# A windowed-attention block on one core: the loop over four bands written out as 133 straight steps

### Which function is being tuned?

```python
h1 = n1_w * arcsinh(h) + n1_b
qkv = h1 @ qkv_w + qkv_b                    # 8 heads of 32
# each pixel attends to its 3 x 3 neighbourhood, clipped at the border
scores = einsum('bijnd,bijmnd->bijnm', q * 32 ** -0.5, nb_k)
attn = softmax(scores, axis=-1)
out = einsum('bijnm,bijmnd->bijnd', attn, nb_v).reshape(B, H, W, C)
h = h + out @ proj_w + proj_b
h2 = n2_w * arcsinh(h) + n2_b
return h + gelu(h2 @ mlp_w1 + mlp_b1, approximate=False) @ mlp_w2 + mlp_b2
```

### What was edited?

The function that runs an engine's steps loses its loop. The same function `step` is now called 133 times with a constant for t, from -3 to 129, on every engine. Each wait value, each address and each test for a band's existence is then a constant when the program is built. Steps, their order and the work in them stay the same.

```diff
         def run(eng, step):
 
 
-            for t in range(-3, XT):
-                step(t, t % XT)
-            with eng.Fori(0, BANDS // XT - 2) as i:
-                for n in range(XT):
-                    step(i * XT + (XT + n), n)
-            for t in range(BANDS - XT, BANDS + 2):
+            for t in range(-3, BANDS + 2):
                 step(t, t % XT)
```

### What does the profiler show before the change?

How to read it: one execution, slowest core, us unless ns; L and a number is a source line. 1 busy time by engine, 2 the same in 40 slices (tenths; PEclk the granted TensorE clock), 3 DMA queues, 4 the chain that set the end, 5 groups by cost and what they waited for, 6 DMA issues and landing times.

```text
span 4903.5 us, 149526 instructions
## 1 busy us (share of the span) xinstructions
PE 4361.5 (89%) x53320; PEld 3118.8 (64%) x53320; DVE 3743.8 (76%) x7717; ACT 3345.0 (68%) x4865; POOL 4044.6 (82%) x5498
## 2 busy tenths in 40 slices
PE   3899899999999989999999989989999998999997
PEld 2666666666666666666666666666666666666665
DVE  4777777877777777778777778777777777787784
ACT  2676677777677666767767667676776767677674
POOL 1788888888888888888888888888888888888885
PEclk9999999999999999999999999999999999999998
DMA  3454444444444444444445444444544444454441
GB/s 79 127 130 121 124 127 127 125 127 125 123 130 126 122 125 126 126 124 130 125 122 130 121 127 126 125 124 123 131 126 122 129 123 124 122 131 125 121 124 54
DMA packets 593557, 600.50 MB, mean 122 GB/s; under 512 B 76558, under 2 KB 540560, under 8 KB 590352
## 3 DMA queue, kind: packets, MB, share of 16 engines
q1 hardware_dynamic: 592912, 591.32, 46.2%
HBM read 197.69 MB, written 135.40 MB: 68 GB/s over the span
## 4 chain that ended last, share of the span: by engine, by line
POOL 47%; issue 32%; PE 15%; ACT 3%; POOLq 1%; DVE 1%; SPq 1%; DMA 0%; ACTq 0%; DVEq 0%
PE ps L384 15%; POOL p_lo L1055 9%; POOL b_lo L1074 8%; POOL g_lo L1084 7%; POOL g_hi L1082 6%; POOL k_win L1102 5%; POOL gate L1049 5%; POOL b_hi L1072 3%; POOL k_win L1112 2%; ACT p_hi L991 2%; POOL k_win L1121 1%; ACT L1000 1%; POOLq L1052 0%; ACT prob L990 0%; POOL a_lo L1064 0%
## 5 line engine op out<-in xcount | busy, mean ns | idle before, releaser
L1055 POOL TENSOR_TENSOR p_lo<-prob,p_hi 100x512 f16<-100x512 f32 x1024 | 1347.4, 1330 | 272.7 <-ACT p_hi L991 272.7
L990 ACT ACTIVATE prob<-ps 100x512 f32<-100x512 f32 x1024 | 615.7, 601 | 960.8 <-PE ps L384 959.7
L818 DVE TENSOR_REDUCE ps<-ps 128x8 f32<-128x800 f32 x512 | 510.5, 997 | 280.4 <-PE ps L384 280.4
L1049 POOL TENSOR_TENSOR gate<-gate_in 1x1 f32<-1x1 f32 x894 | 285.9, 320 | 492.2 <-DVE ln_u L744 434.3
L849 DVE TENSOR_TENSOR o_norm<-ps,recip 64x128 f32<-64x128 f32 x2048 | 591.4, 289 | 52.1
L1084 POOL TENSOR_TENSOR g_lo<-g,g_hi 128x512 f16<-128x512 f32 x512 | 591.9, 1156 | 41.0
L991 ACT ACTIVATE p_hi<-ps 100x512 f16<-100x512 f32 x1024 | 617.7, 603 | 0.0
L384 PEld LDWEIGHTS ps<-v_win,p_hi 100*128 100x128 f16 x8192 | 483.8, 98 | 181.5 <-issue 16.0
L384 PE MATMUL ps<-w_hi,g_hi 128*128 128x256 f16 x2048 | 560.8, 274 | 0.0
L384 PE MATMUL ps<-w_lo,g_hi 128*128 128x256 f16 x2048 | 560.7, 274 | 0.0
L384 PE MATMUL ps<-w_hi,g_lo 128*128 128x256 f16 x2048 | 560.6, 274 | 0.0
(11 more groups left out here) (105 smaller groups left out, 12397.6 us busy)
## 6 DMA issues: line engine op xcount, KB each, us to landing
keys<-k_win SPq DMA_DIRECT2D x1536, 100.0 KB, 2.2
v_win<-v_rows SPq DMA_DIRECT2D x1024, 101.6 KB
queries<-q_nat SPq DMA_DIRECT2D x1536, 64.0 KB
v_rows<-v_nat SPq DMA_DIRECT2D x256, 260.0 KB, 4.5
xin<-in_x_dram SPq DMA_DIRECT2D x128, 512.0 KB, 4.0
out_dram<-y SPq DMA_DIRECT2D x256, 256.0 KB, 2.7
queries<-in_query_mask_dram SPq DMA_DIRECT2D x128, 160.0 KB
keys<-in_mlp_w_dram SPq DMA_DIRECT2D x2, 512.0 KB, 6.2
```

Of the source, the lines that this page charges most:

```text
L818: v.tensor_reduce(maxima_of_pair(), ps[:, B_S:B_S + 2, 0:PAIRS * NK].rearrange("p n (a k) -> p n a k", k=NK), AX.X, ALU.max).then_inc(max3 ...
L990: act.activation(prob[b][0:NK], ps[0:NK, B_ST + b, :], ACT.Exp, scale=INV * INV).then_inc(prob_ready, 1)
L1049: pool.tensor_tensor(gate[:, n:n + 1], gate_in[:], gate_in[:], ALU.add)
L1055: pool.tensor_tensor(p_lo[b][0:NK], prob[b][0:NK], p_hi[b][0:NK], ALU.subtract).then_inc(p_lo_ready, 1)
```

### What were the times without the change?

| | |
|---|---|
| time, median of 3 | 4895.31 us (4894.92 to 4899.79) |
| the profiled execution's own time | 4905.26 us |
| its span | 4903.5 us |
| instructions | 149526 |
| PE, matmuls busy | 4361.5 us (89%) |
| PEld, weight loads busy | 3118.8 us (64%) |
| DVE busy | 3743.8 us (76%) |
| ACT busy | 3345.0 us (68%) |
| POOL busy | 4044.6 us (82%) |
| the chain that ended last | POOL 47%, issue 32%, PE 15%, ACT 3% |
| queue q8, instructions | 475 packets, 7.78 MB |

### Did it help?

The edit saved 2.6% of the run time.

| | before | after |
|---|---|---|
| median | 4895.11 us (4894.11 to 4899.79) | 4765.95 us (4764.23 to 4769.13) |
| ratio | | 0.9735, 95% interval 0.9718 to 0.9752 |
| own time of the profiled execution | 4905.26 us | 4764.23 us |
| its span | 4903.5 us | 4762.4 us |

A forecast was written before the change was run, and what follows sets the result against it. The prediction took a PE, ScalarE, GpSimd cycle of about 36.04 us a step as the limit, plus some 4.7 us a pass at the branch. Removing 30 x (148.84 - 144.16) = 140 us from 4895.3 gave 4755 us, range 4744 to 4775.

The forecast's parts named there:

- The place of the cost: At the branch ending each loop pass, PE shows an unexplained issue gap of 3.29 us; each pass pays some 4.7 us more.
- The refill behind it: Refill behind the loop's branch, said to go away with the branch and register computations; no size of its own.
- The register computations: Computations in registers in the loop's passes, said to be removed by the change; no size of their own.
- The clock: Behind the pause at a pass's end: mean granted clock 0.91 in that step, 1.00 in the next, so some clock lost.
- The longer program should cost nothing at run time: Straight program: no added cost, since the loop's instructions were already fetched every pass (7.78 MB) and written-out steps kept 36.03 us.
- The cycle PE, ScalarE, GpSimd: Within each step: these three engines feeding each other set the steady limit, about 36.04 us a step.
- The size: Gain over the loop's passes: 30 x (148.84 - 144.16) = 140 us, taken off 4895.3 us.
- The way to the other side: In 120 steps, fetch stalls or less PE clock add 1.2 us each, ending near 4900 us; slower by over 0.2%: 0.02.

### Why was the prediction right, and which of its sizes were off?

The main cause: TensorE's branch back to the head of the loop found the loop's first instructions gone from its instruction memory, so TensorE stood still for 3.2 to 4.6 us while they were fetched, 29 times and 105 us in all, and ran at half its clock (0.50) for 3.4 or 6.8 us, from between 1.7 us before and 0.7 us after the end of each branch. These 29 steps were 136 us too long in all; of the 31 us that are not pause, 28 lie at the 18 ends of a pass where the clock was low for 6.8 us. With the loop put back on TensorE alone the kernel took 4889.5 us of the original's 4895.1; with the loop on all engines, but its branch announced at the head of each pass so that the fetch came early, it took 4771.1 us. TensorE's branch lasted 3.9 us (median) in the original, 3.8 in the first and 0.36 in the second. The written-out program took 4766.0 us. The original itself took between 4892.2 and 4896.4 us in the three series of runs, so of a few us between kernels of different series the times alone tell nothing.

- **The place of the cost.** It was said that a pass pays some 4.7 us at the branch, on TensorE, where the engine waits for nothing that the profile shows. That was right: 136 us lie in the 29 steps that cross the end of a pass, and putting the loop back on TensorE alone brought back all but some 7 us of the time. Why those 7 us stay away is open.
- **"The refill behind it".** Right, and the experiments show it, where the prediction only named it. Announcing the branch took the pause away with branch and registers in place. The instructions were still fetched in every pass (7.32 MB on TensorE's instruction queue, 7.78 in the original, 6.95 in the straight program). In the original one packet of that queue starts inside each taken branch; with the branch announced none does. A loop of two steps on TensorE alone, which its memory holds (0.56 MB on that queue, none of it between 321 and 4593 us), took 4775.7 us with 59 taken branches of 0.21 us. The straight program's 6.95 MB of TensorE instructions over about 130 steps are 53 KB a step. By this estimate a target some 107 KB back (two steps) was not fetched again and one some 214 KB back (four steps) was; where between them the limit lies was not tried.
- **The register computations.** The prediction listed them with what goes away, without a price of their own. They cost little: with all of them in place and the branch announced the kernel was 5 us above the straight one, and that holds the branches' remaining 0.36 us too. Two of the four steps of each pass took 36.09 us there, over 36.02 us in the straight program, which makes 4 to 5 us.
- **The clock.** Right that the pause also costs clock. At two ends of a pass with the same pause (3.38 and 3.39 us) the step was 3.7 us too long where the granted clock stood at 0.50 for 3.4 us, and 5.0 us where it stood there for 6.8 us, which was so at 18 of the 29 ends. In the straight program, which has no such pause, it is 1.00 from 178 to 4655 us. What decides between 3.4 and 6.8 us was not shown.
- **"The longer program should cost nothing at run time".** Right but for a remainder: steps are 36.02 us all through, except four of 36.8 us, 32 steps apart, and three of 36.24 us, some 4 us in all. They are also there with the loop on TensorE alone, and absent with the loop on DVE alone. That points at DVE's straight program, but they are absent too with thirty loops of one pass each, where DVE's steps are written out as well, with three instructions more a pass; the cause is open. The ground given was that the original fetched its loop again in every pass, and for TensorE it did: its instruction queue moved 7.78 MB there and 6.95 MB in the straight program.
- **"The cycle PE, ScalarE, GpSimd".** The step length held (36.04 us said, 36.02 measured), and the sum used nothing else of it. The engines named did not: the chain after is 71% GpSimd, 8% TensorE, 7% DVE and 1% ScalarE, so DVE stands where ScalarE was named.
- **The size, 140 us forecast and 129 us measured.** The term was 30 ends of a pass at 4.68 us. Only 29 branches are taken, which makes it 136 us. And it was read from a profiled execution of 4905.3 us but taken off the median of 4895.3 us, 10 us lower. From one profiled span to the other the gain is 141.1 us, which the forecast met; where the runs in between are shorter, no trace shows. In that account, the 136 us of branches, 2 us of shorter steps elsewhere in the loop, 3.2 us ahead of the first of the steps compared and 3.8 us in the last four steps, less the 4 us above, make 141 us. The 3.2 and the 3.8 us lie in code that both kernels have written out, and have no explanation; the first of the steps compared begins between 172.1 and 175.8 us in the eight profiled kernels (175.5 before, 172.3 after, 174.8 with the loop on DVE alone, which was as fast as the straight program).
- **The way to the other side**, a program without repeats that stalls as often or a clock that falls under unbroken work, did not come: most steps took 36.02 us, and the granted clock was 1.00 from 178 to 4655 us.

### What carries over to other kernels?

On TensorE of this kernel the loop was cheap where its body stayed in the engine's instruction memory (two steps in a pass, 0.21 us a branch), or where its branch was announced early (four steps, 0.36 us a branch for 3.9 us). With a loop of one's own, look at the branch's own duration per engine and at the bytes of the instruction queues, not at the number of branches. Here one engine's 3.9 us mattered and another's pause of 2.6 us at the same place did not, so ask of each pause whether the chain passes it. When a gain is summed from a profile, take it off that profiled execution's own time or expect the difference to the median to come back as an error.

### What did the runs show that was not expected?

- A loop body of two steps was faster than one of four although it branched twice as often. With the loop on TensorE alone the kernel took 4889.5 us with 29 taken branches of a four-step pass, 4827.5 us with 14 of an eight-step pass, and 4775.7 us with 59 of a two-step pass.
- A branch's record can hide its pause. DVE's branch is recorded with 63 ns, but its next vector operation came 2.56 us late for no wait that the profile shows. TensorE's is recorded with the whole pause (3.77 us at 2038 us, where the engine stood still for 3.38 us).
- That DVE pause cost nothing: with the loop on DVE alone the kernel took 4763.3 us, where some 4836 us were expected from the pause alone.
- One and the same pause of 3.4 us cost 3.7 or 5.0 us, by how long the clock stayed at the lower level. Over all 29 ends of a pass the step was too long by 3.8 us on average where the clock was low for 3.4 us (11 ends) and by 5.25 us where it was low for 6.8 us (18 ends), with pauses of 3.5 and 3.7 us on average.
